# Five kinds of loads move from SyncE's queue to GpSimd's, each released by a count of split weight tiles

## The chip, the cores and the metric

One Trainium2 chip, all 8 NeuronCores, four batches of the input on each core. The time is that of the device in microseconds (us), of the slowest of the eight cores. Before the change it was 246.71 us, the median of three runs (245.41 to 247.62). A lower number is better.

## The reference

The input x has 32 batches of 128 channels by 2048 columns. Two layers follow each other, and x is added to the result:

```python
att  = softmax(gelu(gelu(cond @ W0 + b0) @ W1 + b1) @ W2 + b2)   # 8 weights for each batch
mix  = einsum('bk,koi->boi', att, weight)                         # one 128 x 128 matrix for each batch
y    = einsum('boi,bih->boh', mix, x) + (att @ bias_k)[:, :, None]
logits  = y @ W_router.T + b_router                               # 8 experts
weights = sparsemax(logits)
h    = einsum('bsd,edr->bser', y, lora_A)                         # rank 16 for each expert
out  = x + y @ W_base.T + b_base + einsum('bser,bse,ero->bso', h, weights, lora_B)
```

W_base is 2048 by 2048; all data are in float32.

## The kernel before, in words

**The algebra.** The kernel does not compute y. It multiplies x by all the weights first (lora_A, the router and W_base side by side, 2184 columns), which gives u = x W, and then multiplies u from the left with the 128 by 128 matrix mix of the batch. The bias of y comes back as the sum of each weight column times one number for each row (mixb).

**Blocks and chunks.** The 2184 columns are cut into five blocks of 438 or 436 columns (WIDTH). The depth of 2048 is cut into 16 chunks (CHUNKS) of 128. So there are 80 weight tiles (NW), each 128 by 438 or 436, and the kernel numbers them 0 to 79: tile g belongs to block g // 16 and chunk g % 16. Block 0 holds the 136 columns of lora_A and the router.

**Split precision.** Each tile of float32 is split into a high part, which ScalarE copies in the type fp32r (hi_x, hi_w), and a low part, the difference, which VectorE makes (lo_x, lo_w). A product is three matmuls: high by high, high by low and low by high (split_product). For each chunk TensorE does this for four batches, so 12 matmuls for each weight tile. VectorE also adds up the weight tiles of a block (add_w), and the semaphore w_split counts the weight tiles whose low part is done.

**Loads before.** SyncE (SP) issues all loads in one program (line 231 to 248). Weight tiles go through a ring of six raw buffers (WRAW): the load of tile g waits until tile g - 6 was split and added. The tiles of x go through a ring of four (XRAW), and the four LoRA pieces (lora_B in quarters) use the same four buffers after them, by way of load_x. Between the tiles SP issues, each after a fixed tile: the mixing weights (kern, after tile 8), the LoRA pieces (after tiles 28 to 31), the bias (bias_bc, after tile 33) and the rows of x that are added to the output (load_res, after tiles 30, 32, 48, 64 and 78, for blocks 0 to 4). The rows have two buffers, so from block 2 on load_res first waits until the outputs of the block two before have been stored; while SP waits there, the tiles behind it wait too.

**The order around the change.** Every engine has its own program, and waits are semaphores. VectorE's program has, after the sum over tile 34, the routing (route, line 445): it takes the logits and the LoRA projections of block 0, does the sparsemax and writes hw, the projections times the expert weights. Four tiles later comes hwt_lo, then the biased rows (add_agg, which is the first reader of bias_bc and of the rows) and finish. TensorE's program has, in block 1, the transposes of hw behind chunk 10 (line 678 to 681), the output products of block 0 behind chunks 12 to 15, and the spreading of the sums behind chunk 14, which waits for the first finished output. VectorE mixes the kernels (mix_kernels, first reader of kern) beside tiles 17 to 24. ScalarE's program has, behind the copy of tile 24, copy_wsum(0): it copies the spread sums of block 0 from PSUM into wsum_bc, and TensorE waits for that (free_bank, semaphore wsum_ready) before the first matmul of block 1. The copies (hi_x) of the LoRA pieces stand in ScalarE's program behind the weight tiles that LORA_AFTER names, and their splits (lo_x) in VectorE's likewise.

GpSimd only writes some constants at the start and is then idle.

Of the kernel before, what the change touches and what calls it, by code (L numbers as in the profile page):

```python
# [16 lines left out]
BATCH = ALL_BATCH // CORES  # L17
# [6 lines left out]
P = 128  # L24
# [3 lines left out]
CHUNKS = HID // P  # L28
BANK = 512
# [3 lines left out]
BLOCKS = -(-COLS // BANK)  # L33
# [4 lines left out]
BASE = [START[n] + LEAD[n] - RT for n in range(BLOCKS)]  # L38
NOUT = [WIDTH[n] - LEAD[n] for n in range(BLOCKS)]
LAST = BLOCKS - 1  # L40
NW = BLOCKS * CHUNKS
# [3 lines left out]
XRAW = 4  # L45
LORA_PIECES = DOUT // BANK
# [12 lines left out]
MIX_FROM = CHUNKS + 1  # L59


LORA_AFTER, BIAS_AFTER = 28, 33
RES_AFTER = [30] + [(n + 1) * CHUNKS for n in range(1, LAST)] + [NW - 2]

WARM_UP = 8

# [18 lines left out]
def build(nc, x_t, x_rows, w_tiles, lora_b, b_base, b_router, weight, bias_k, b2, cond_pack, out):  # L85
    with ExitStack() as ctx:
# [3 lines left out]
        def sem(name):  # L90
            return ctx.enter_context(nc.semaphore(name))
# [19 lines left out]
        res = sb("res", [P, 2, BATCH, WMAX])  # L111
        bias_bc = sb("bias_bc", [P, DOUT])
# [27 lines left out]

        x_raw_in = [sem(f"x_raw_in{s}") for s in range(XRAW)]
        w_raw_in = [sem(f"w_raw_in{s}") for s in range(WRAW)]
        x_hi_done = sem("x_hi_done")
        x_split = sem("x_split")
        w_hi_done = sem("w_hi_done")
        w_split = sem("w_split")
# [51 lines left out]
        def x_item(i):  # L198

            raw = x_raw[:, i % XRAW, :]  # L200
            if i < CHUNKS:
                return raw, x_hi[:, i, :], x_lo[:, i, :]
            cols = slice((i - CHUNKS) * BANK, (i - CHUNKS + 1) * BANK)
            return raw, b_hi[:, cols], b_lo[:, cols]
# [6 lines left out]
        @block.sync  # L211
        def _(sp):
            def load_x(i):
                if i >= XRAW:
                    sp.wait_ge(x_split, i - XRAW + 1)
                src = x_t[i, :, :] if i < CHUNKS else lora_b[:, (i - CHUNKS) * BANK:(i - CHUNKS + 1) * BANK]
                sp.dma_start(x_item(i)[0], src).then_inc(x_raw_in[i % XRAW], 16)

            def load_w(g):
                if g >= WRAW:  # L220
                    sp.wait_ge(w_split, g - WRAW + 1)
                    sp.wait_ge(wsum_added, sums_after(g - WRAW))
                sp.dma_start(w_item(g)[0], w_tiles[g // CHUNKS][g % CHUNKS, :, :]).then_inc(w_raw_in[g % WRAW], 16)  # L223

            def load_res(n):
                if n >= 2:
                    sp.wait_ge(stored[n % 2], n // 2 * BATCH * 16)
                sp.dma_start(res[:, n % 2, :, 0:NOUT[n]],
                             x_rows[:, :, BASE[n]:BASE[n] + NOUT[n]].rearrange("b p n -> p b n")).then_inc(res_in[n % 2], 16)

            for g in range(NW):
                if g < CHUNKS:
                    load_x(g)
                load_w(g)
                if g == 1:
                    sp.dma_start(pack[:, :], cond_pack).then_inc(pack_in, 16)
                if g == 3:
                    sp.dma_start(b2_bc[:, :], b2.partition_broadcast(BATCH)).then_inc(small_in, 16)
                    sp.dma_start(bk[:, :], bias_k).then_inc(small_in, 16)
                    sp.dma_start(brt_bc[:, :], b_router.partition_broadcast(P)).then_inc(small_in, 16)  # L240
                if g == 8:
                    sp.dma_start(kern[:, :, :], weight).then_inc(kern_in, 16)
                if LORA_AFTER <= g < LORA_AFTER + LORA_PIECES:
                    load_x(CHUNKS + g - LORA_AFTER)
                if g == BIAS_AFTER:
                    sp.dma_start(bias_bc[:, :], b_base.partition_broadcast(P)).then_inc(bias_in, 16)
                if g in RES_AFTER:
                    load_res(RES_AFTER.index(g))

            for n in (LAST - 1, LAST):  # L250
                for b in range(BATCH):
                    for i, (c0, c1) in enumerate(pieces(n, b)):
                        sp.wait_ge(final_done, nth(n, b) + i)
                        sp.dma_start(out[b, :, BASE[n] + c0:BASE[n] + c1], res[:, n % 2, b, c0:c1]).then_inc(stored[n % 2], 16)
            for s in range(2):
                stores = sum(len(pieces(n, b)) for n in range(s, BLOCKS, 2) for b in range(BATCH))
                sp.wait_ge(stored[s], stores * 16)
# [3 lines left out]
        def _(pool):  # L261
# [5 lines left out]
            for e in range(EXP):  # L267
                nc.gpsimd.memset(inv_k[:, e:e + 1], 1.0 / (e + 1)).then_inc(consts, 1)


        @block.scalar
        def _(act):
            def copy(dst, src):
                return nc.scalar.activation(dst, src, ACT.Copy)  # L274

            def hi_x(i):
                raw, hi, _ = x_item(i)
                act.wait_ge(x_raw_in[i % XRAW], (i // XRAW + 1) * 16)
                copy(hi, raw).then_inc(x_hi_done, 1)

            def hi_w(g):
                raw, hi, _ = w_item(g)
                act.wait_ge(w_raw_in[g % WRAW], (g // WRAW + 1) * 16)
                if g >= RING:
                    act.wait_ge(chunk_used, g - RING + 1)
                copy(hi, raw).then_inc(w_hi_done, 1)

            def hi_u(n, b):
                if n == LAST:
                    act.wait_ge(batch_done, b + 1)  # L290
                else:
                    act.wait_ge(chunk_used, (n + 1) * CHUNKS)
                if n >= 1:
                    act.wait_ge(out_done, nth(n - 1, b))
                copy(u_hi[:, b, 0:WIDTH[n]], ps[:, n % 2, b, 0:WIDTH[n]]).then_inc(u_hi_done, 1)

            def hi_wsum(n):
                act.wait_ge(wsum_added, (n + 1) * (CHUNKS - 1))
                if n >= 1:
                    act.wait_ge(wsum_spread, n)  # L300
                copy(wsum_hi[:, 0:WIDTH[n]], wsum[:, n % 2, 0:WIDTH[n]]).then_inc(wsum_hi_done, 1)

            def copy_wsum(n):
                act.wait_ge(wsum_spread, n + 1)
                if n >= 2:
                    act.wait_ge(agg_added, nth(n - 2, BATCH - 1))
                copy(wsum_bc[:, n % 2, 0:WIDTH[n]], ps[:, (n + 1) % 2, 0, 0:WIDTH[n]]).then_inc(wsum_ready, 1)

            def store(n, b):
                act.wait_ge(final_done, nth(n, b))  # L310
                act.dma_start(out[b, :, BASE[n]:BASE[n] + NOUT[n]], res[:, n % 2, b, 0:NOUT[n]]).then_inc(stored[n % 2], 16)

            def gelu(layer):
                act.wait_ge(att_mm, layer + 1)
                nc.scalar.activation(hid[:, layer, :], ps[:, 1, 0, 0:BATCH], ACT.Gelu,  # L315
                                     bias=pack[:, CP_B0 + layer:CP_B0 + layer + 1]).then_inc(att_act, 1)

            for g in range(RING):
                if g == ACT_GELU1:
                    gelu(0)  # L320
                if g == ACT_GELU2:
                    gelu(1)
                if g == ACT_EXP:
                    act.wait_ge(att_dve, 1)
                    nc.scalar.activation(lg[:, :], lg[:, :], ACT.Exp).then_inc(att_act, 1)  # L325
                hi_x(g)
                hi_w(g)

            for q in range(NW - CHUNKS):
                n, c = q // CHUNKS, q % CHUNKS  # L330
                hi_w(q + RING)
                if LORA_AFTER <= q + RING < LORA_AFTER + LORA_PIECES:
                    hi_x(CHUNKS + q + RING - LORA_AFTER)
                if c == SUM_SPLIT[n]:
                    hi_wsum(n)
                if c == SUM_COPY[n]:
                    copy_wsum(n)
                if n == 1 and c == HWT_AT - BEHIND:
                    for b in range(BATCH):
                        act.wait_ge(hwt_done, b + 1)  # L340
                        copy(hwt_hi[:, b, :], ps[:, 0, b, 0:P]).then_inc(hwt_hi_done, 1)
                for b in range(BATCH):
                    if n >= 1 and c == min((MIX0_AT if n == 1 else MIX_AT)[b] + 2, CHUNKS - 1):
                        store(n - 1, b)
                if c == U_AT[n]:
                    for b in range(BATCH):
                        hi_u(n, b)
            hi_wsum(LAST)
            hi_u(LAST, 0)
            copy_wsum(LAST)  # L350
            for b in range(1, BATCH):
                hi_u(LAST, b)
# [404 lines left out]
```

## Time and profile before

| what | value |
|---|---|
| median of three runs | 246.71 us |
| the profiled execution | 247.26 us |
| its span, slowest core (core 5) | 245.1 us |
| spans of the eight cores | 239.7 to 245.1 us |
| TensorE busy | 227.0 us (93%) |
| VectorE busy | 156.9 us (64%) |
| ScalarE busy | 75.0 us (31%) |
| GpSimd busy | 1.2 us |
| read from HBM, for each core | 29.05 MB |

The span reaches from the first to the last instruction of a core; 2.16 us of the profiled execution lie outside it. PE is TensorE, PEld its weight loads, DVE is VectorE, ACT ScalarE, POOL GpSimd and SP SyncE. A "q" behind a name means the engine's queue of instructions, where DMAs are issued. Matmuls overlap each other in the records: one lasts 0.36 us, but the next begins 0.20 us after it.

### The profile page before, as it was taken

What the parts mean: (1) busy time and instruction counts of PE and PEld (TensorE: products, weight loads), DVE (VectorE), ACT (ScalarE), POOL (GpSimd) and SP (SyncE); (2) the same over time, 40 slices, a digit from 0 to 9 for tenths busy, and PEclk for the clock granted to TensorE, in tenths of its full rate; (3) what the DMA queues carried; (4) which work ended last, traced back from release to release, by engine and by line L of the source; (5) the groups of instructions that cost most, each with busy time, mean ns of one, the idle gap of its engine ahead of it and who ended that gap; (6) DMA issues with size and microseconds to landing.
All of it is one profiled execution on the core that took longest, in us unless ns stands there. A gap on an engine that the chain in (4) does not pass through costs nothing.

```text
span 245.1 us, 3105 instructions; the slowest of 8 cores (239.7 to 245.1 us)
## 1 busy us (share of the span) xinstructions
PE 227.0 (93%) x1125; PEld 211.8 (86%) x1125; DVE 156.9 (64%) x315; ACT 75.0 (31%) x140; POOL 1.2 (0%) x15
## 2 busy tenths in 40 slices
PE   6999999999993599999999999999999999999950
PEld 4998998999993599989999999999999999999930
DVE  3599799999935998797754559744555938100120
ACT  4594965352324332402232162013225001000000
POOL 1000000000000000000000000000000000000000
PEclk9999999999998599999999999999999999999995
DMA  6799985468996264448995831566620061101110
GB/s 146 226 338 286 300 235 146 114 143 177 279 280 207 60 143 108 105 141 212 208 172 110 218 109 38 148 145 117 179 70 0 1 115 34 36 9 30 36 35 2
DMA packets 20679, 33.45 MB, mean 136 GB/s; under 512 B 2224, under 2 KB 17848, under 8 KB 20536
## 3 DMA queue, kind: packets, MB, share of 16 engines
q1 hardware_dynamic: 18936, 30.84, 49.7%
q10 hardware_dynamic: 1728, 2.41, 4.0%
q8 instruction: 9, 0.15, 0.3%
q14 instruction: 6, 0.05, 0.1%
HBM read 29.05 MB, written 4.19 MB: 136 GB/s over the span
## 4 chain that ended last, share of the span: by engine, by line
PE 61%; DVE 20%; DMA 11%; ACT 3%; SPq 1%; issue 1%; DVEq 0%
PE ps L571 20%; PE ps L572 20%; PE ps L573 20%; DMA w_raw<-in_w_tiles 8%; DVE wsum L380 5%; DVE w_lo L358 5%; DMA x_raw<-in_x_t 3%; DVE mix L436 3%; DVE x_lo L358 2%; DVE u_lo L358 1%; ACT x_hi L274 1%; ACT w_hi L274 1%; ACT L325 1%; ACT L315 1%; SPq L223 1%
## 5 line engine op out<-in xcount | busy, mean ns | idle before, releaser
L571 PE MATMUL ps<-w_hi,x_hi 128*128 128x436 f32 (+1 forms) x316 | 115.3, 365 | 0.0
L572 PE MATMUL ps<-w_lo,x_hi 128*128 128x436 f32 (+1 forms) x316 | 114.4, 362 | 0.0
L573 PE MATMUL ps<-w_hi,x_lo 128*128 128x436 f32 (+1 forms) x316 | 114.3, 362 | 0.0
L274 ACT ACTIVATE w_hi<-w_raw 128x436 fp32r<-128x436 f32 (+1 forms) x80 | 45.2, 569 | 96.4 <-PE ps L573 60.8
L358 DVE TENSOR_TENSOR w_lo<-w_raw,w_hi 128x436 fp32r<-128x436 f32 (+1 forms) x80 | 48.7, 610 | 40.1 <-ACT w_hi L274 40.1
L571 PEld LDWEIGHTS ps<-w_hi,x_hi 128*128 128x128 f32 x316 | 59.9, 190 | 3.4
L573 PEld LDWEIGHTS ps<-w_hi,x_lo 128*128 128x128 f32 x316 | 59.8, 189 | 3.6
L572 PEld LDWEIGHTS ps<-w_lo,x_hi 128*128 128x128 f32 x316 | 59.8, 189 | 3.3
L380 DVE TENSOR_TENSOR wsum<-wsum,w_raw 128x436 f32<-128x436 f32 (+1 forms) x70 | 42.5, 608 | 0.0
L274 ACT ACTIVATE u_hi<-ps 128x436 fp32r<-128x436 f32 (+1 forms) x20 | 9.3, 535 | 43.1 <-PE ps L573 41.6
L510 DVE TENSOR_TENSOR res<-ps,res 128x436 f32<-128x436 f32 (+3 forms) x21 | 11.6, 560 | 16.3 <-PE ps L573 15.7
L358 DVE TENSOR_TENSOR u_lo<-ps,u_hi 128x436 fp32r<-128x436 f32 (+1 forms) x20 | 11.1, 606 | 15.9 <-ACT u_hi L274 15.9
L358 DVE TENSOR_TENSOR x_lo<-x_raw,x_hi 128x512 fp32r<-128x512 f32 x16 | 10.9, 683 | 6.5 <-ACT x_hi L274 6.5
L274 ACT ACTIVATE x_hi<-x_raw 128x512 fp32r<-128x512 f32 x16 | 10.0, 627 | 9.4 <-DMA x_raw<-in_x_t 9.1
L501 DVE SCALAR_TENSOR_TENSOR res<-wsum_bc,mixb,res 128x436 f32<-128x436 f32 (+2 forms) x20 | 11.6, 642 | 0.2
L496 DVE TENSOR_TENSOR res<-res,bias_bc 128x1744 f32<-128x1744 f32 (+2 forms) x5 | 9.3, 1858 | 0.0
L571 PE MATMUL ps<-u_hi,mix_hi 128*128 128x436 f32 (+3 forms) x23 | 7.8, 339 | 0.5 <-DVE u_lo L358 0.5
L436 DVE SCALAR_TENSOR_TENSOR mix<-kern,att_bc,mix 128x128 f32<-128x128 f32 x28 | 8.0, 353 | 0.0
L573 PE MATMUL ps<-u_hi,mix_lo 128*128 128x436 f32 (+3 forms) x23 | 7.7, 335 | 0.0
L572 PE MATMUL ps<-u_lo,mix_hi 128*128 128x436 f32 (+3 forms) x23 | 7.7, 335 | 0.0
L572 PE MATMUL ps<-b_lo,hwt_hi 128*128 128x436 f32 (+2 forms) x20 | 7.0, 351 | 0.0
L571 PE MATMUL ps<-b_hi,hwt_hi 128*128 128x436 f32 (+2 forms) x20 | 7.0, 351 | 0.0
(84 smaller groups left out, 91.2 us busy)
## 6 DMA issues: line engine op xcount, KB each, us to landing
w_raw<-in_w_tiles SPq DMA_DIRECT2D x48, 218.0 KB, 4.2
w_raw<-in_w_tiles SPq DMA_DIRECT2D x32, 219.0 KB, 5.1
x_raw<-in_x_t SPq DMA_DIRECT2D x16, 256.0 KB, 5.7
res<-in_x_rows SPq DMA_DIRECT2D x3, 872.0 KB, 6.6
out<-res SPq DMA_DIRECT2D x7, 218.0 KB, 4.5
x_raw<-in_lora_b SPq DMA_DIRECT2D x4, 256.0 KB, 6.7
bias_bc<-in_b_base SPq DMA_DIRECT2D x1, 1024.0 KB, 13.2
res<-in_x_rows SPq DMA_DIRECT2D x1, 876.0 KB, 12.4
```

The lines of the kernel that those rows point to most:

```text
L223: sp.dma_start(w_item(g)[0], w_tiles[g // CHUNKS][g % CHUNKS, :, :]).then_inc(w_raw_in[g % WRAW], 16)
L274: return nc.scalar.activation(dst, src, ACT.Copy)
L315: nc.scalar.activation(hid[:, layer, :], ps[:, 1, 0, 0:BATCH], ACT.Gelu, bias=pack[:, CP_B0 + layer:CP_B0 + layer + 1]).then_inc(att_act, 1)
L358: return nc.vector.tensor_tensor(out=out, in0=a, in1=hi.bitcast(F32), op=ALU.subtract)
L380: nc.vector.tensor_tensor(out=total, in0=w_item(g - 1)[0] if c == 1 else total, in1=w_item(g)[0], op=ALU.add)\
L436: nc.vector.scalar_tensor_tensor(out=mix[:, b, :], in0=kern[:, k, :], scalar=coef, in1=mix[:, b, :], op0=ALU.mult, op1=ALU.add).then_inc(m ...
L496: nc.vector.tensor_tensor(out=rows, in0=rows, in1=bias, op=ALU.add).then_inc(res_biased, 1)
L501: nc.vector.scalar_tensor_tensor(out=rows, in0=wsum_bc[:, n % 2, LEAD[n]:WIDTH[n]], scalar=mixb[:, b:b + 1], in1=rows, op0=ALU.mult, op1=A ...
L510: nc.vector.tensor_tensor(out=rows, in0=ps[:, bank_set, b, LEAD[n] + c0:LEAD[n] + c1], in1=rows, op=ALU.add)\
L571: mm(dst, a_hi, m_hi, start=start, stop=False)
L572: mm(dst, a_hi, m_lo, start=False, stop=False)
L573: return mm(dst, a_lo, m_hi, start=False, stop=stop)
```

## The change

The loads of the mixing weights, the bias, the four LoRA pieces and the rows of x are taken out of SP's program and put into GpSimd's, in this order: mixing weights, bias, LoRA pieces, rows of blocks 0 to 4. Each of the first eight waits until so many weight tiles have been split (w_split): 7 for the mixing weights, 17 for the bias, 22 to 25 for the LoRA pieces, 27 and 37 for the rows of blocks 0 and 1. The rows of blocks 2 to 4 wait only for the stores, as before. The LoRA pieces get a semaphore each, for which ScalarE now waits. SP's program keeps the x tiles, the weight tiles, the small inputs and the last stores. What is loaded, and every computing instruction, stays.

```diff
-LORA_AFTER, BIAS_AFTER = 28, 33
-RES_AFTER = [30] + [(n + 1) * CHUNKS for n in range(1, LAST)] + [NW - 2]
+LORA_AFTER, BIAS_AFTER = 22, 17
+KERN_AFTER, ROWS_AFTER = 7, [27, 37]
...
+        lora_in = [sem(f"lora_in{i}") for i in range(LORA_PIECES)]
...
-                if g == 8:
-                    sp.dma_start(kern[:, :, :], weight).then_inc(kern_in, 16)
-                if LORA_AFTER <= g < LORA_AFTER + LORA_PIECES:
-                    load_x(CHUNKS + g - LORA_AFTER)
-                if g == BIAS_AFTER:
-                    sp.dma_start(bias_bc[:, :], b_base.partition_broadcast(P)).then_inc(bias_in, 16)
-                if g in RES_AFTER:
-                    load_res(RES_AFTER.index(g))
...
+            def load_lora(i):
+
+                col = i * BANK
+                pool.wait_ge(x_split, CHUNKS + i - XRAW + 1)
+                pool.dma_start(x_item(CHUNKS + i)[0], lora_b[:, col:col + BANK]).then_inc(lora_in[i], 16)
+
+            def load_rows(n):
+
+                if n >= 2:
+                    pool.wait_ge(stored[n % 2], n // 2 * BATCH * 16)
+                pool.dma_start(res[:, n % 2, :, 0:NOUT[n]],
+                               x_rows[:, :, BASE[n]:BASE[n] + NOUT[n]].rearrange("b p n -> p b n")).then_inc(res_in[n % 2], 16)
+
+            pool.wait_ge(w_split, KERN_AFTER)
+            pool.dma_start(kern[:, :, :], weight).then_inc(kern_in, 16)
+            pool.wait_ge(w_split, BIAS_AFTER)
+            pool.dma_start(bias_bc[:, :], b_base.partition_broadcast(P)).then_inc(bias_in, 16)
+            for i in range(LORA_PIECES):
+                pool.wait_ge(w_split, LORA_AFTER + i)
+                load_lora(i)
+            for n in range(BLOCKS):
+                if n < 2:
+                    pool.wait_ge(w_split, ROWS_AFTER[n])
+                load_rows(n)
...
-                act.wait_ge(x_raw_in[i % XRAW], (i // XRAW + 1) * 16)
+                if i < CHUNKS:
+                    act.wait_ge(x_raw_in[i % XRAW], (i // XRAW + 1) * 16)
+                else:
+                    act.wait_ge(lora_in[i - CHUNKS], 16)
```

LORA_AFTER is also read by the programs of ScalarE and VectorE (lines 332 and 532), which place the splitting of LoRA piece i behind tile LORA_AFTER + i. With the new value of 22 the four splits stand behind tiles 22 to 25 there, where they stood behind tiles 28 to 31.

## Rows read from the trace of the kernel before

**Rows 1.** the page, busy time by engine and the granted clock in 40 slices

```profile
PE 227.0 (93%) x1125; PEld 211.8 (86%) x1125; DVE 156.9 (64%) x315; ACT 75.0 (31%) x140; POOL 1.2 (0%) x15
...
PEclk9999999999998599999999999999999999999995
```

**Rows 2.** spans and mean granted clock, core 4

```profile
core 4: 244.7 us, clock 0.974
```

**Rows 3.** waits of core 4: total us, times, longest

```profile
PE ps L681 <- DVE hw L484: 5.9, 1, 5.9
```

**Rows 4.** chain of waits, core 5: start us, us, what

```profile
63.11 13.10 DMA w_raw<-in_w_tiles
```

**Rows 5.** tile w_raw, core 5: issue times in ns; landing of its loads

```profile
L223 SPq DMA_DIRECT2D w_raw<-in_w_tiles x80: 327/328/1956, 1.2 to 174.7; - x80
...
DMA to landing us min/median/max: 2.4/4.5/13.1
```

**Rows 6.** timeline of SP's queue, core 5: start us, us, line, transfer

```profile
50.76 0.43 SPq L217 DMA_DIRECT2D x_raw<-in_lora_b  x1
```

**Rows 7.** the page, DMA issues: count, KB each, us to landing

```profile
x_raw<-in_lora_b SPq DMA_DIRECT2D x4, 256.0 KB, 6.7
bias_bc<-in_b_base SPq DMA_DIRECT2D x1, 1024.0 KB, 13.2
```

**Rows 8.** timeline of DVE, core 4

```profile
47.93 0.61 DVE L358 TENSOR_TENSOR w_lo<-w_raw,w_hi 128x438 fp32r<-128x438 f32 x1
...
50.03 0.61 DVE L358 TENSOR_TENSOR w_lo<-w_raw,w_hi 128x438 fp32r<-128x438 f32 x1
...
70.96 0.61 DVE L358 TENSOR_TENSOR w_lo<-w_raw,w_hi 128x436 fp32r<-128x436 f32 x1 [0.98 <-ACT w_hi L274]
...
76.04 0.61 DVE L358 TENSOR_TENSOR w_lo<-w_raw,w_hi 128x436 fp32r<-128x436 f32 x1 [3.94 <-ACT w_hi L274]
```

**Rows 9.** stretches, core 5: length, PE, PEld, DVE, ACT, POOL, clock, DMA share, GB/s

```profile
40.00:50.00 10.00, 10.00 (x52) 9.43 (x51) 10.00 (x29) 4.63 (x10) 0.00 (x0) 1.00 0.49 132
76.00:78.00 2.00, 0.00 (x0) 0.00 (x0) 1.17 (x3) 1.74 (x4) 0.00 (x0) 1.00 0.68 249
80.00:82.00 2.00, 0.00 (x0) 0.00 (x0) 1.83 (x9) 0.00 (x0) 0.00 (x0) 0.50 0.03 10
```

**Rows 10.** timeline of PE, core 4

```profile
42.98 0.36 PE L571 MATMUL ps<-w_hi,x_hi 128*128 128x438 f32 x1
...
75.22 0.36 PE L573 MATMUL ps<-w_hi,x_lo 128*128 128x438 f32 x1
81.45 1.12 PE L681 MATMUL ps<-ident,hw 128*128 128x128 f32 x4 [5.87 <-DVE hw L484]
...
88.50 0.30 PE L571 MATMUL ps<-u_hi,mix_hi 128*128 128x302 f32 x1
```

**Rows 11.** timeline of PE, core 5

```profile
82.25 1.12 PE L681 MATMUL ps<-ident,hw 128*128 128x128 f32 x4 [6.37 <-DVE hw L484]
...
88.82 0.30 PE L571 MATMUL ps<-u_hi,mix_hi 128*128 128x302 f32 x1
```

**Rows 12.** timeline of PE, core 3

```profile
83.00 1.11 PE L681 MATMUL ps<-ident,hw 128*128 128x128 f32 x4 [6.79 <-DVE hw L484]
...
91.05 0.30 PE L571 MATMUL ps<-u_hi,mix_hi 128*128 128x302 f32 x1
```

**Rows 13.** timeline of ACT, core 4

```profile
46.17 0.52 ACT L274 ACTIVATE wsum_bc<-ps 128x438 f32<-128x438 f32 x1
...
56.19 0.63 ACT L274 ACTIVATE b_hi<-x_raw 128x512 fp32r<-128x512 f32 x1 [0.84 <-DMA x_raw<-in_lora_b]
```

**Rows 14.** tile x_raw, core 5: the splits of the LoRA pieces, ns min/median/max

```profile
L358 DVE TENSOR_TENSOR b_lo<-x_raw,b_hi x4: 690/691/693, 63.0 to 67.9; 128x512 fp32r<-128x512 f32 x4
```

**Rows 15.** timeline of SP's queue, core 4: first LoRA piece

```profile
51.63 0.43 SPq L217 DMA_DIRECT2D x_raw<-in_lora_b  x1
```

**Rows 16.** timeline of ACT, core 5: first LoRA copy

```profile
54.25 0.63 ACT L274 ACTIVATE b_hi<-x_raw 128x512 fp32r<-128x512 f32 x1 [0.76 <-DMA x_raw<-in_lora_b]
```

More of the change, by code:

```diff
@@ L215, in load_x @@
                     sp.wait_ge(x_split, i - XRAW + 1)
-                src = x_t[i, :, :] if i < CHUNKS else lora_b[:, (i - CHUNKS) * BANK:(i - CHUNKS + 1) * BANK]
-                sp.dma_start(x_item(i)[0], src).then_inc(x_raw_in[i % XRAW], 16)
+                sp.dma_start(x_item(i)[0], x_t[i, :, :]).then_inc(x_raw_in[i % XRAW], 16)
             def load_w(g):
@@ L223, in load_w @@
                 sp.dma_start(w_item(g)[0], w_tiles[g // CHUNKS][g % CHUNKS, :, :]).then_inc(w_raw_in[g % WRAW], 16)
[L225 to L229, printed above, removed]
             for g in range(NW):
```

## The prediction

> **What bounds the kernel now.** I read the page first: TensorE (PE) is busy 227.0 of 245.1 us, and its granted clock dips once, in slices 13 and 14 [rows 1]. The cores come next: core 4, with 244.7 us, is within 0.4 us of the slowest [rows 2]; I work on it because the change hurts it most, as shown below. Its waits name one large PE wait behind the start, 5.9 us for hw, the result of the routing on VectorE (DVE) [rows 3]. Elsewhere PE issues a matmul each 0.20 us without a gap, so a load is worth only what it does to a wait of PE.
>
> The chain of waits of core 5 shows why hw is late: tile 34, behind which the routing stands in DVE's program, was issued at 63.11 us and took 13.10 us to land [rows 4], where the median tile takes 4.5 [rows 5]. In front of it SP had put, from 50.76 us on, the four LoRA pieces, rows of two blocks and the bias [rows 6]; the bias alone is 1,024 KB [rows 7]. DVE on core 4 idles 0.98 + 3.94 = 4.9 us for tiles 33 and 34 [rows 8]. After the idle time the granted clock is 0.50 (the 1.2 GHz level) where it was 1.00 up to 78 us [rows 9]. From the transposes of hw to the first output product are 4.8 us of matmuls (24 at 0.20) and 0.4 of transposes at full clock, 5.2; measured are 7.05 on core 4 [rows 10], 6.57 on core 5 [rows 11], 8.05 on core 3 [rows 12]. So such a stop costs 1.4 to 2.9 us of clock on top. On core 4 the stop costs 81.45 - 75.42 = 6.0, plus 1.85, together 7.9 us.
>
> **What the change removes.** Bias and rows of block 1 leave the queue ahead of tiles 33 and 34; the bias goes at tile 16's split, about 39 us, and in 40 to 50 us DMA is only half used (0.49, [rows 9]). If that were all, the stop would shrink from 6.0 to 6.0 - 4.9 = 1.1 us with no fall of the clock: 7.9 - 1.1 = 6.8 us gained.
>
> **What it adds.** LORA_AFTER becomes 22, and the constant also places the splits of the pieces in the programs of ScalarE (ACT) and DVE. Behind its copy of tile 22 ACT now waits for piece 0, behind tile 23 for piece 1, behind tile 24 for piece 2. But piece i is released only when DVE has split tile 21 + i, and ACT is ahead of DVE: on core 4 it copies tile 24 by 46.2 us, while tile 21 is split only at 47.93 + 0.61 = 48.5 [rows 8, 13]. So ACT stops at about 44 us and waits for loads that nobody has issued. What is queued behind it: the copies of tiles 23 and on, and, behind piece 2, copy_wsum(0), the copy of block 0's sums out of PSUM, now at 46.17 [rows 13]. PE waits for exactly that copy (free_bank, wsum_ready) before its first matmul of block 1. Two chunks behind the spreading of the sums, PE is there at 42.98 + 24 x 0.20 = 47.8 us [rows 10]. It will find no copy.
>
> How long? Let L be the time from a release to the landing of a piece. Piece 0 lands at 48.5 + L. Then in a row: ACT's copy 0.63, DVE's split of the piece 0.69, four mixing ops 1.05, the split of tile 23 0.61, 3.0 us together (the mixing is what a split and a sum, 0.5 each, leave of the 2.10 between two splits, [rows 8]; the piece's two from [rows 13, 14]). Only this split releases piece 2, so it lands at 48.5 + 3.0 + 2L = 51.5 + 2L; its copy 0.63 and copy_wsum 0.52 give 52.7 + 2L. Piece 1, released at 50.6, is not later: 50.6 + L, with ACT's two copies behind it, precedes the second landing.
>
> L is not in the trace for a load that GpSimd issues; bounds by the nearest rows: the quickest weight tile, 2.4 us, from below [rows 5]; LoRA's median in the crowd, 6.7, plus SP's longest issue, 1.96, from above [rows 5, 7]. The nearest: first LoRA pieces, in a quiet queue, 51.63 to 56.19 on core 4, 4.6, and 50.76 to 54.25 on core 5, 3.5, both with ACT waiting for the landing [rows 6, 13, 15, 16]. I take their mean, 4.0, plus 1.0 for GpSimd's issue, the middle of 0 and 1.96: L = 5.0. The Trainium skill, DMA: Bandwidth & Descriptors, section Specifications, states about 1 us to the first byte on GpSimd's path against 0.6 on SyncE's; by its 0.4 in place of my 1.0 the estimate would be 1.2 us lower.
>
> PE resumes at 52.7 + 10.0 = 62.7 instead of 47.8, a stop of 14.9 us, and the clock falls as in the other stop: 2.2, the middle of 1.4 and 2.9.
>
> *The wait for hw then.* DVE is held by piece 0 for L - 1.9 (release to its own arrival: sum and split and sum of tile 22 and the mixing between) and by piece 2 for L + 0.6 - 3.2, together about 5.5 us, but PE comes to the transposes 17.1 us later than now, at 92. The routing needs PE's low products behind chunk 22, about 82, and takes 4.3 us: hw at 86 to 87, in time. All 7.9 us of the old stop go.
>
> *The rest.* The mixing weights go out some 3 us later, with about 20 us until DVE reads them: 0. The rows of block 1 are released by tile 36 and read in block 2: 0. Blocks 2 to 4 no longer stop SP, but no PE wait stood behind that: 0. The bias at 39 us can delay tiles 22 to 24 by its own time (1,024 KB at the 249 GB/s of a crowded stretch are 4.1 us, [rows 9]), and ACT, waiting until 53 in any case, covers it: 0. GpSimd has nothing else to do behind its 1.2 us of memsets.
>
> **Sum**, core 4: 244.7 + 14.9 + 2.2 - 7.9 = 253.9. The same steps leave every other core below it, core 5 by less than 1 us. The profiled execution took 247.26 us for 245.1, 2.16 around the span: 256.1. It lay 0.55 above the median of 246.71, so the median goes to **255.5 us**.
>
> **Rivals.** *A, forecast*, 80%: the stop of PE at block 1, with L between 3.5 and 7.0. Each microsecond of L counts twice: 255.5 - 3.0 = 252.5 and 255.5 + 4.0 = 259.5; 0.8 of clock beyond each end gives 251.7 to 260.3.
>
> *B, faster*, 5%: ACT is not held, because the pieces are there, or copy_wsum is not behind them. Then only the gain is left: 246.7 - 6.8 = 239.9. It decides at 52.7 + 2L below 47.8, which no positive L gives; it needs my reading of the order to be wrong. For it: the crowd at tile 34 really goes.
>
> *C, no change*, 4%: a short stop (L near the lower bound 2.4, and no loss of clock) against the gain: 255.5 - 5.2 - 2.2 = 248.1. Against it: 9.7 us of idle PE (52.7 + 4.8 - 47.8) without a fall of the clock, where 6 us of it halved the clock. The skill, in the page named, section Issuing engines are not separate DMA queues, has all three issuers share 16 engines and save only issue time; were the queue the only thing changed, its answer would be 246.7 too. What counts here is who releases what, not the engine.
>
> *D, much slower*, 11%: GpSimd's loads are slow, L at 8.7 or more, which adds 2 x 3.7 = 7.4: 262.9, and L = 10 gives 265.5. DVE is busy 10.00 of 10 us at 40 to 50 [rows 9]. If GpSimd's issue must wait for a gap of DVE, L grows by a DVE op each time. The skill, SBUF — State Buffer, section SBUF: two separate sides, has GpSimd locked out from writing descriptors while DVE runs an op in a two-port mode; of DVE's ops between the releases none reads like one, only the cast of mix_hi (0.43 us) behind piece 2, which no run here shows.
>
> **Numbers.** The range is 251.7 to 260.3, the whole of A; B, C and D stay out with 20%. A measurement of this kernel tells about 1% (2.5 us) from no change; slower by more holds for A and D, 0.91; same is C, 0.04; faster B, 0.05.
>
> **What would show it.** Right: PE's largest wait is the first matmul of block 1 behind ACT's copy into wsum_bc, 12 to 18 us, with granted clock 0.50 at its end; ACT waits for lora_b twice, for pieces 0 and 2; copy_wsum at about 62; no wait for hw; tile 34 lands in 4 to 7 us. Wrong: copy_wsum before 50 us; a wait for hw above 2 us; or pieces 0 and 2 that land within 3 us or after 8.

## The result and the profile after

| kernel | median, us | runs | against the kernel before |
|---|---|---|---|
| before, beside the changed kernel | 247.17 | 4 (245.41 to 247.71) | |
| changed | 253.9 | 4 (253.69 to 255.35) | 1.0291, 95% interval 1.0228 to 1.0355 |

The changed kernel is slower, by 2.7% by the medians of the table and by 2.9% against the 246.71 us on record ahead of the change. Two more executions of it took 252.49 and 255.02 us. The forecast was 255.5 with a range of 251.7 to 260.3. In some executions the cores of one die (0 to 3 or 4 to 7) ran at a lower granted clock and took longer, whatever the kernel, so the times below are those of the other executions, and for e7 and e8, where it was cores 0 to 3 every time, I read the spans of cores 4 to 7. On another chip (run e5 below) the same kernel took 256.78 against 247.81, with a ratio on record of 1.0405 (1.0334 to 1.0477). The two intervals just overlap, so a loss larger by one per cent there is likely but not certain. The forecast of 8.8 us lies between the two losses by the medians, 6.7 and 9.0 us.

The profiled execution took 255.35 us, with a span of 253.6 on cores 4 and 5. I follow core 4, as in the prediction. First the page of the changed kernel: busy time of TensorE (PE) and its neighbours, the granted clock in 40 slices of 6.3 us, and two kinds of DMA issue (count, KB each, us to landing).

```profile
PE 226.9 (89%) x1125; PEld 211.0 (83%) x1125; DVE 157.4 (62%) x315; ACT 74.6 (29%) x140; POOL 8.3 (3%) x26
...
PEclk9999999965799999999999999999999999999995
...
bias_bc<-in_b_base POOLq DMA_DIRECT2D x1, 1024.0 KB, 9.0
x_raw<-in_lora_b POOLq DMA_DIRECT2D x4, 256.0 KB, 4.5
```

PE has the same work as before, 226.9 us against 227.0 [rows 1]; the difference is idle time. The dip of the clock has moved from slices 13 and 14 to slices 9 to 11. Bias and LoRA pieces land faster than before, 9.0 and 4.5 us against 13.2 and 6.7 [rows 7]. Judged by its transfers alone, the change would be a success.

Waits of core 4 (engine, line, what it waited for: total us, times, longest):

```profile
DVE w_lo L372 <- ACT w_hi L285: 35.1, 27, 2.1
...
PE ps L585 <- ACT wsum_bc L285: 13.4, 1, 13.4
ACT b_hi L285 <- DMA x_raw<-in_lora_b: 11.8, 4, 4.4
...
DVE b_lo L372 <- ACT b_hi L285: 4.8, 3, 3.0
DVE low L473 <- PE ps L587: 4.8, 1, 4.8
```

The 5.9 us in which PE waited for hw, the result of the routing, [rows 3] have no counterpart. In its place stands one wait of 13.4 us on ScalarE's (ACT's) copy into wsum_bc. ACT itself waited four times, 11.8 us in all, for LoRA pieces. VectorE (DVE) now waits for PE before the routing (the row of `low`), where PE used to wait for DVE.

Now the same core in order of time. First GpSimd (POOL), then DVE, then ACT, then PE (start us, busy us, engine, line, operation, and in brackets the idle time before it and what ended it):

```profile
48.19 0.54 POOL L260 DMA_DIRECT2D x_raw<-in_lora_b  x1 [8.99 <-DVE w_lo L372]
50.30 0.54 POOL L260 DMA_DIRECT2D x_raw<-in_lora_b  x1 [1.56 <-DVE w_lo L372]
56.05 0.54 POOL L260 DMA_DIRECT2D x_raw<-in_lora_b  x1 [5.21 <-DVE w_lo L372]
```

```profile
47.29 0.61 DVE L372 TENSOR_TENSOR w_lo<-w_raw,w_hi 128x438 fp32r<-128x438 f32 x1
...
53.49 0.69 DVE L372 TENSOR_TENSOR b_lo<-x_raw,b_hi 128x512 fp32r<-128x512 f32 x1 [2.96 <-ACT b_hi L285]
54.10 1.13 DVE L450 SCALAR_TENSOR_TENSOR mix<-kern,att_bc,mix 128x128 f32<-128x128 f32 x4
55.15 0.61 DVE L372 TENSOR_TENSOR w_lo<-w_raw,w_hi 128x438 fp32r<-128x438 f32 x1
...
84.99 0.69 DVE L498 TENSOR_TENSOR hw<-low,wts 128x512 f32<-128x512 f32 x1
```

```profile
47.87 0.57 ACT L285 ACTIVATE w_hi<-w_raw 128x438 fp32r<-128x438 f32 x1 [6.32 <-DMA w_raw<-in_w_tiles]
52.83 0.63 ACT L285 ACTIVATE b_hi<-x_raw 128x512 fp32r<-128x512 f32 x1 [4.39 <-DMA x_raw<-in_lora_b]
53.36 0.55 ACT L285 ACTIVATE w_hi<-w_raw 128x438 fp32r<-128x438 f32 x1
56.16 0.63 ACT L285 ACTIVATE b_hi<-x_raw 128x512 fp32r<-128x512 f32 x1 [2.24 <-DMA x_raw<-in_lora_b]
56.69 0.55 ACT L285 ACTIVATE w_hi<-w_raw 128x438 fp32r<-128x438 f32 x1
60.22 0.63 ACT L285 ACTIVATE b_hi<-x_raw 128x512 fp32r<-128x512 f32 x1 [2.98 <-DMA x_raw<-in_lora_b]
60.76 0.52 ACT L285 ACTIVATE wsum_bc<-ps 128x438 f32<-128x438 f32 x1
```

```profile
47.61 0.36 PE L587 MATMUL ps<-w_hi,x_lo 128*128 128x438 f32 x1
61.42 0.70 PE L585 MATMUL ps<-w_hi,x_hi 128*128 128x438 f32 x1 [13.45 <-ACT wsum_bc L285]
...
66.90 0.36 PE L585 MATMUL ps<-w_hi,x_hi 128*128 128x438 f32 x1
...
91.57 0.60 PE L695 MATMUL ps<-ident,hw 128*128 128x128 f32 x4
...
96.81 0.30 PE L585 MATMUL ps<-u_hi,mix_hi 128*128 128x302 f32 x1
```

Read across the four: DVE finishes tile 21 at 47.29 + 0.61 = 47.90, and only then does GpSimd issue piece 0, at 48.19. ACT has copied tile 22 by 48.4 (not by 44, as forecast, since it waited 6.32 us for the tile) and stands still until that piece is there, at 52.83. DVE's program has the split of piece 0 and four mixing operations ahead of tile 23, so it idles 2.96 us for ACT's copy of the piece and splits tile 23 at 55.15 to 55.76. Only then does GpSimd issue piece 2, at 56.05. That piece is there at 60.22, and the copy into wsum_bc, queued right behind it, starts at 60.76. PE has been waiting since its last matmul of block 0, started at 47.61.

Stretches of core 4 around the stop (stretch, its length, busy us and instructions of PE, PEld, DVE, ACT and POOL, granted clock, DMA share, GB/s):

```profile
47.80:61.40 13.60, 0.17 (x1) 0.01 (x1) 8.82 (x23) 3.93 (x8) 2.16 (x4) 0.69 0.62 156
61.40:67.00 5.60, 5.58 (x16) 5.12 (x17) 5.53 (x14) 3.44 (x8) 0.51 (x1) 0.52 0.40 108
67.00:76.00 9.00, 9.00 (x47) 8.51 (x46) 9.00 (x19) 4.20 (x9) 0.26 (x1) 1.00 0.90 201
```

Behind the stop the granted clock is 0.52, close to the 1.2 GHz level, and then 1.00 (2.4 GHz). From 61.42 to 66.90 us PE starts 15 matmuls in 5.48 us, where 15 at 0.20 are 3.0.

**The account of core 4.** PE's last matmul starts at 244.30 where it started at 235.99, 8.3 us later. The stop is 61.42 - 47.81 = 13.6, the clock behind it 5.48 - 3.0 = 2.5; the remainder, 16.1 - 8.3 = 7.8, is what came back from the old stop. Read directly it is nearly the same: the 5.9 us of waiting are gone, and from the transposes to the first output product are 96.81 - 91.57 = 5.2 us instead of 7.05 [rows 10], together 7.7. From the start of the last matmul to the end are 9.3 us instead of 8.7, which makes the span 253.6 - 244.7 = 8.9 longer; I did not follow these 0.6 us.

### The profile page after: what moved, and what is told of

Same layout as the page of the kernel before. It is cut to its first block, busy times and chain, and to the rows that moved or that the text cites. A ratio compares the mean times of both kernels' runs of the same rounds, so it can differ in the third digit from the quotient of the medians.

```text
span 253.6 us, 3109 instructions; the slowest of 8 cores (248.3 to 253.6 us)
## 1 busy us (share of the span) xinstructions
PE 226.9 (89%) x1125; PEld 211.0 (83%) x1125; DVE 157.4 (62%) x315; ACT 74.6 (29%) x140; POOL 8.3 (3%) x26
## 4 chain that ended last, share of the span: by engine, by line
PE 70%; issue 14%; DMA 5%; DVE 4%; ACT 2%; SPq 1%; POOL 1%; DVEq 0%; POOLq 0%
PE ps L585 23%; PE ps L586 23%; PE ps L587 23%; DMA x_raw<-in_x_t 3%; DMA x_raw<-in_lora_b 2%; DVE w_lo L372 1%; DVE wsum L394 1%; DVE x_lo L372 1%; SPq L223 1%; ACT L329 1%; SPq L217 0%; ACT x_hi L285 0%; POOL x_raw L260 0%; DVE res L524 0%; PE ps L622 0%
## 5 line engine op out<-in xcount | busy, mean ns | idle before, releaser
L585 PE MATMUL ps<-w_hi,x_hi 128*128 128x436 f32 (+1 forms) x316 | 116.1, 367 | 14.7 <-ACT wsum_bc L285 13.4
L372 DVE TENSOR_TENSOR w_lo<-w_raw,w_hi 128x436 fp32r<-128x436 f32 (+1 forms) x80 | 48.5, 608 | 35.2 <-ACT w_hi L285 35.1
L372 DVE TENSOR_TENSOR x_lo<-x_raw,x_hi 128x512 fp32r<-128x512 f32 x16 | 10.9, 683 | 5.3 <-ACT x_hi L285 5.0
L266 POOL DMA_DIRECT2D res<-in_x_rows x5 | 3.8, 757 | 116.7 <-DMA out<-res 89.6
```

Of the source, the lines that this page charges most:

```text
L266: pool.dma_start(res[:, n % 2, :, 0:NOUT[n]], x_rows[:, :, BASE[n]:BASE[n] + NOUT[n]].rearrange("b p n -> p b n")).then_inc(res_in[n % 2], 16)
L372: return nc.vector.tensor_tensor(out=out, in0=a, in1=hi.bitcast(F32), op=ALU.subtract)
L585: mm(dst, a_hi, m_hi, start=start, stop=False)
```

## The experiments

Theory T: the time is lost because the constant that moves the LoRA loads also moves their splits on ACT and DVE ahead of block 0's copy of the sums, and each piece is released by a split that itself waits for an earlier piece. Rivals: the loads are slow because GpSimd issues them; the earlier bias or rows crowd out the weight tiles; the copy alone, with no chain of loads ahead of it, is what matters. "Late splits" below is this edit of the changed kernel, in both the programs of ACT and DVE:

```
+LORA_SPLIT = 28
...
-                if LORA_AFTER <= q + RING < LORA_AFTER + LORA_PIECES:
-                    hi_x(CHUNKS + q + RING - LORA_AFTER)
+                if LORA_SPLIT <= q + RING < LORA_SPLIT + LORA_PIECES:
+                    hi_x(CHUNKS + q + RING - LORA_SPLIT)
```

e1 to e4 ran on another chip, from which no time of the kernel before can be used. I read them against the 247.17 and 253.9 us above; between chips the median of the kernel before differs by 2 us (245.85 to 247.81), so differences of that size say nothing here.

**e1: late splits.** The loads stay at tiles 22 to 25 on GpSimd.

> The changed kernel, but the splits of the LoRA pieces on ScalarE and VectorE stand behind tiles 28 to 31 again; GpSimd's loads and their release counts stay. Theory (the place of the splits costs the time): the stop before block 1 is gone, and the crowd ahead of tile 34 stays away, so the time goes from 253.9 to 238.5 to 241.5 us, PE's wait for hw is 0 to 1.5 us. Rival (loads issued by GpSimd are what costs): the time stays above 250 us. Rival (the two effects are one, no gain without the early LoRA splits): about 247 us.

Measured: 240.35, 241.34 and 241.94 us, 12.6 below the changed kernel and 5.8 below the kernel before. PE's 13.4 us wait is gone, with nothing changed in the queues, and PE waits for hw on no core. What is left is up to 3.1 us on the same copy, on core 4 (taken up with f1 and f2). This is the undoing that T asked for, and the rival of slow loads from GpSimd asked for more than 250.

**e2: the kernel before with every load still on SP, at the new places, and late splits.**

```
-LORA_AFTER, BIAS_AFTER = 28, 33
-RES_AFTER = [30] + [(n + 1) * CHUNKS for n in range(1, LAST)] + [NW - 2]
+LORA_AFTER, BIAS_AFTER = 27, 22
+LORA_SPLIT = 28
+RES_AFTER = [32, 42] + [(n + 1) * CHUNKS for n in range(2, LAST)] + [NW - 2]
```

> The kernel before, all loads on SP's queue, only placed among the tiles where the changed kernel's counts would release them: bias after tile 22, LoRA pieces after tiles 27 to 30, rows of blocks 0 and 1 after tiles 32 and 42; splits behind tiles 28 to 31 as before. Theory (release times matter, not the issuing engine): within 1 us of the run with GpSimd's queue and late splits, 238.5 to 242. Rival (a second queue is what helps, because bulk loads then share instead of standing in front): the wait for hw stays at 3 us or more, 244 to 247.

The mixing weights and the rows of blocks 2 to 4 stay where the kernel before has them. Measured: 240.49, 241.1 and 243.76 us, a median of 241.1 beside the 241.34 of e1, and PE waits for hw on no core. So the gain that the change was able to bring is had without GpSimd. The places count, not the issuer.

**e3: the changed kernel with the copy ahead of all LoRA splits.**

```
-SUM_COPY = [8] + [14] * LAST
+SUM_COPY = [5] + [14] * LAST
```

> The changed kernel, with only the copy of block 0's spread sums moved from behind tile 24 to behind tile 21 on ScalarE, ahead of the first LoRA piece. Theory (PE stands for this copy alone, and the pieces hold VectorE besides): the 13.4 us stop before block 1 is gone; VectorE still loses 4.8 us to the pieces (2.96 + 0.54 + 1.27), so hw comes 4.8 us late against the chance of a full gain and PE waits there 5 to 6 us with a fall of the clock: 245 to 248 us. Rival (nothing else is wrong with the early splits): 239 to 241 us. Rival (the copy is not what PE waits for): 253 to 255.

Measured: 244.33 and 244.66 us, just under the range that I expected. One number moved, and by the medians 9.4 us are gone. The delay in ACT and DVE is still there; PE meets it later and in two smaller parts. Waits of core 5 in e3 (total us, times, longest):

```profile
PE ps L695 <- DVE hw L498: 2.8, 1, 2.8
PE ps L585 <- DVE u_lo L372: 2.6, 2, 2.1
```

Stretches of core 5 in e3 around the two (columns as above):

```profile
60.00:66.00 6.00, 4.46 (x23) 3.85 (x21) 5.60 (x13) 4.24 (x10) 0.07 (x1) 1.00 0.34 89
66.00:72.00 6.00, 5.46 (x30) 4.93 (x31) 6.00 (x12) 2.17 (x5) 0.70 (x1) 1.00 0.89 224
72.00:80.00 8.00, 6.26 (x32) 5.58 (x30) 6.89 (x25) 3.40 (x6) 0.00 (x0) 1.00 0.72 183
80.00:86.00 6.00, 4.89 (x27) 4.66 (x28) 5.97 (x17) 2.72 (x8) 0.76 (x1) 1.00 0.28 54
```

PE is idle for 0.5 to 1.7 us in each of them, and the granted clock stays at 1.00 through all four. So it does on cores 2 and 3, but not on the other five, where it falls after the first of the two stops. Core 4 of e3, its stretches and its timeline of PE (the products of u and mix for the routing, which wait for u_lo, the low part of u, then the tiles again):

```profile
60.00:66.00 6.00, 4.19 (x21) 3.59 (x20) 5.93 (x14) 4.67 (x11) 0.49 (x1) 1.00 0.33 98
66.00:72.00 6.00, 5.88 (x22) 5.47 (x23) 6.00 (x13) 1.65 (x4) 0.28 (x1) 0.56 0.89 204
```

```profile
66.12 0.33 PE L585 MATMUL ps<-u_hi,mix_hi 128*128 128x136 f32 x1 [1.93 <-DVE u_lo L372]
...
68.56 0.67 PE L585 MATMUL ps<-w_hi,x_hi 128*128 128x438 f32 x1
...
73.41 0.44 PE L586 MATMUL ps<-w_lo,x_hi 128*128 128x438 f32 x1
```

From 68.56 to 73.41 PE starts 13 matmuls in 4.85 us, where 13 at 0.20 are 2.6: behind a stop of 1.9 us the clock costs another 2.2. The wait on hw is back, with 1.1 to 2.9 us on six of the eight cores instead of the 5 to 6 expected, because DVE reaches the routing late and PE no longer comes as late as in the changed kernel. That fits the other half of the prediction, by which the old stop vanished in the changed kernel since PE came later; the bias that no longer stood ahead of tile 34 is the other reason, as e1 and e2 show, where PE is not late and waits for hw on no core.

**e4 and e6: GpSimd made slower.** Ahead of each LoRA load GpSimd does three (e4) or six (e6) memsets of a tile that nothing reads, each waited for:

```
+                for k in range(6):
+                    nc.gpsimd.memset(idle[:, :], 0.0).then_inc(idled, 1)
+                    pool.wait_ge(idled, 6 * i + k + 1)
```

> The changed kernel with three memsets of 128x448 on GpSimd, each waited for, ahead of the load of each LoRA piece, so each piece lands some 1.6 us later. Theory (pieces 0 and 2 follow each other in the chain to the copy, so the delay counts twice): 3.2 us more, 256.5 to 258. Rival (one piece alone sets the stop): 1.6 us more, 255 to 256. Rival (the stop has another cause): 253.9 as before.

Measured, e4: 254.34, 255.61 and 257.39 us; PE's stop 15.0 us on the mean of the cores against 13.2 in the changed kernel. The median lies in the range of the rival with one load, and by the time alone e4 settles nothing. Each piece was issued 1.8 us later, but from GpSimd's first instruction for the pieces to the end of the copy it was only 2.1 us more (means of the cores, 15.07 against 12.98), because the four pieces landed 0.7 to 0.9 us sooner after their issue. Two loads in the chain give 2 x 1.8 less the 1.3 by which pieces 0 and 2 landed sooner, 2.3; one load gives 1.8 - 0.7 = 1.1. So the traces speak for two. Whether the sooner landing came from the other chip or from the memsets was left to e5.

**e5: the changed kernel again, as the base of e6 to e8.**

> The changed kernel once more, as the base of the three beside it on this chip. Both theories: 253.7 to 255.4 us, PE's stop on the wsum copy 11.5 to 13.9 us over the cores (mean 13.2). It tells how long a LoRA piece takes from its issue on GpSimd to the end of its load on this chip: if 4.6, 5.2, 4.1 and 4.1 us for pieces 0 to 3, the shorter 4.0, 4.3, 3.4 and 3.3 us of the run with three memsets came from the memsets (GpSimd busy just before the issue); if these are also near 3.4 to 4.3, it was the other chip.

Measured: 256.49, 256.78 and 257.56 us, beside 247.81 (244.97 to 247.97, 7 runs) of the kernel before. From issue to ACT's use the pieces took 4.45, 5.28, 3.96 and 3.93 us on the mean of the cores, as in the changed kernel on the first chip (4.62, 5.18, 4.08, 4.07). So these two chips don't differ in it, which speaks for the memsets; but in e6, on this chip and with twice the memsets, piece 1 landed 1.8 us sooner, pieces 0 and 3 0.4 and piece 2 not at all (4.02, 3.50, 3.94 and 3.48). Why, no run here tells. The time is 1 to 2 us above the top of what I expected, while PE's stops, 10.9 to 13.6 us, are no longer; the granted clock over the whole span is lower on this chip, 0.922 to 0.954 against 0.954 to 0.969.

> The changed kernel with six waited memsets of GpSimd (twice the three of the earlier run) ahead of each LoRA load: each piece is issued some 3.2 us later after its release. Theory (two loads, those of pieces 0 and 2, stand one behind the other in the chain to the wsum copy): the copy ends 2 x (3.2 - 0.7) to 2 x 3.2 = 5.0 to 6.4 us later than in the changed kernel beside it, PE's stop is 18 to 20 us, the time 259 to 262 us. Rival (only one load is in the chain): 2.5 to 3.2 us later, 256.5 to 258 us. Rival (the queue's loads are not in the chain at all): no change.

Measured, e6: 262.71, 262.89 and 264.13 us, by the medians 6.1 above e5, and PE's stop 16.6 to 19.0 us (259 to 262 and 18 to 20 were expected). Core 0 of e6, the timelines of GpSimd and of ACT, and the waits of PE:

```profile
48.45 3.12 POOL L263 MEMSET idle<- 128x448 f32 x6 [9.45 <-DVE w_lo L377]
51.86 0.54 POOL L265 DMA_DIRECT2D x_raw<-in_lora_b  x1 [0.30 <-POOL idle L263]
```

```profile
68.19 0.52 ACT L290 ACTIVATE wsum_bc<-ps 128x438 f32<-128x438 f32 x1
```

```profile
PE ps L590 <- ACT wsum_bc L290: 18.6, 1, 18.6
```

Each piece leaves 51.86 - 48.45 = 3.4 us later. From GpSimd's first instruction for the pieces to the end of the copy it takes 18.83 us on the mean of the cores, against 12.68 in e5: 6.15 more. Twice 3.4, less the 0.45 by which pieces 0 and 2 together landed sooner, is 6.35. The rival with one load in the chain asked for 2.5 to 3.2. Two loads stand behind one another between the release and the copy.

**e7 and e8: what is left of the stop in e1.** e7 is late splits with `SUM_COPY = [5] + ...`; e8 is late splits with the bias released by 20 split tiles instead of 17:

```
-LORA_AFTER, BIAS_AFTER = 22, 17
+LORA_AFTER, BIAS_AFTER = 22, 20
```

> The changed kernel with the LoRA splits back behind tiles 28 to 31 (LORA_SPLIT = 28, the loads stay at 22 to 25) and block 0's wsum copy behind tile 21 in place of tile 24. Theory: late splits alone gave 240.4 to 241.9 us with PE still stopped up to 3.1 us on core 4 because the bias load holds up tiles 22 to 24 and the copy stands behind tile 24; with the copy ahead of them this stop goes, and the time is 238 to 240 us. Rival (the stop only moves to tiles 22 to 24 themselves, w_lo or w_hi of block 1, since the late tiles are needed anyway): 240.5 to 242 us.

> Late splits (LORA_SPLIT = 28) with the copy where it was, behind tile 24, and the bias load released by 20 split tiles in place of 17. Theory: the tiles 22 to 24 are then loaded ahead of the bias, the wsum copy no longer waits for them, and the later tiles 25 to 27 are needed late enough: 238 to 240 us, no PE stop on the copy over 0.5 us. Rival (the bias now holds up the LoRA pieces, released at 22 to 25, or the tiles behind them): the stop turns up at the hardware weights or at block 1's tiles, 240 to 243 us.

The medians, 245.46 and 245.5 us against the 247.81 of the kernel before, do not show the 238 to 240 that I expected. On cores 4 to 7 the spans are 232.8 to 236.6 us (e7) and 234.3 to 238.7 (e8), beside 253.2 to 254.1 in e5. In neither does any core wait for the copy. Either edit removes the last of this stop; which is better these runs don't tell. Moving the bias alone (e8) shows that it is the bias that holds up the tiles ahead of the copy.

**f1 to f4: two by two, on one chip.** Kernel before beside them: 245.85 us (245.06 to 248.21, 7 runs). f1 is e1 again and f3 is e2 again; f2 is e7 again, and f4 is f3 with the early copy.

> First of four side by side on one chip, two by two: who issues the loads (GpSimd or SP, at the same places in the order of tiles) and where block 0's wsum copy stands (behind tile 24 or behind tile 21). This one: GpSimd's queue, copy behind tile 24, LoRA splits behind tiles 28 to 31. Both theories: 240 to 242 us on an even chip; PE stops of 0.4 to 3.1 us on the wsum copy on some cores.

> GpSimd's queue, copy behind tile 21, late splits. Theory: the stops on the copy are gone and the slowest core is 1 to 2 us earlier than with the copy behind tile 24: 238.5 to 240.5 us. Rival (the span is set by other cores' tile waits and the copy's stop is worth nothing): equal within 0.5 us.

> All loads on SP's queue at the same places, copy behind tile 24, late splits. Theory (the change's effect is the order of work, not the queue that issues): within 1.5 us of the GpSimd kernel with the copy there, 240 to 243 us. Rival (SP's issues in line with the tiles cost, or GpSimd's longer way costs): apart by over 2 us.

> All loads on SP's queue at the same places, copy behind tile 21, late splits. Theory: within 1.5 us of the GpSimd kernel with that copy, 238.5 to 241 us. Rival: apart by over 2 us, in the same direction as the pair with the copy behind tile 24.

| | copy behind tile 24 | copy behind tile 21 |
|---|---|---|
| GpSimd issues | f1: 240.39 (239.38 to 242.22), ratio 0.9781 (0.9711 to 0.985) | f2: 239.0 (238.85 to 239.61), ratio 0.9723 (0.9657 to 0.9788) |
| SP issues | f3: 243.46 (241.78 to 244.46), ratio 0.989 (0.9818 to 0.9963) | f4: 239.44 (238.59 to 239.94), ratio 0.973 (0.9673 to 0.9788) |

f2 has the lowest median of this study, 6.85 us below the kernel before. With the early copy the queue makes no difference that can be measured (0.4 us). With the late copy SP's version is 3.1 us behind, more than the 1.5 I expected; the rival wanted the same gap in both columns, and that fell too. The gap is not steady: e1 and e2, the same two kernels on another chip, were 0.2 us apart. Here is core 4 of f1 and then core 5 of f3, each with the timeline of the queue that issues the bias, the timeline of ACT, and the wait of PE:

```profile
39.27 0.55 POOL L273 DMA_DIRECT2D bias_bc<-in_b_base  x1 [18.40 <-DVE w_lo L373]
```

```profile
47.58 0.57 ACT L286 ACTIVATE w_hi<-w_raw 128x438 fp32r<-128x438 f32 x1 [4.90 <-DMA w_raw<-in_w_tiles]
49.53 1.16 ACT L286 ACTIVATE w_hi<-w_raw 128x438 fp32r<-128x438 f32 x2 [1.39 <-DMA w_raw<-in_w_tiles]
50.60 0.52 ACT L286 ACTIVATE wsum_bc<-ps 128x438 f32<-128x438 f32 x1
```

```profile
PE ps L586 <- ACT wsum_bc L286: 3.1, 1, 3.1
```

```profile
41.24 0.42 SPq L247 DMA_DIRECT2D bias_bc<-in_b_base  x1
```

```profile
50.32 1.11 ACT L275 ACTIVATE w_hi<-w_raw 128x438 fp32r<-128x438 f32 x2 [4.54 <-DMA w_raw<-in_w_tiles]
51.33 0.52 ACT L275 ACTIVATE wsum_bc<-ps 128x438 f32<-128x438 f32 x1
```

```profile
PE ps L572 <- ACT wsum_bc L275: 3.6, 1, 3.6
```

In the 8 to 9 us after the bias is issued ACT waits 4.5 to 4.9 us for weight tiles that were issued beside it, and the copy stands behind tile 24. In f3 the bias is issued 2 us later, between the loads of tiles 22 and 23, and the copy comes 0.7 us later; whether this is the whole of the 3.1 us was not tested. In f1 five cores wait 0.6 to 3.1 us on the copy, 9.4 in all; in f3 five cores wait 1.7 to 3.6, 15.1 in all; in e2, the kernel of f3, five wait 0.4 to 3.3, 8.6 in all. In f2 and f4 none does. The timeline of ACT on core 4 of f2, and the granted clock from the page of f2 (its slowest core):

```profile
43.21 0.54 ACT L286 ACTIVATE wsum_bc<-ps 128x438 f32<-128x438 f32 x1 [2.24 <-PE ps L623]
```

```profile
PEclk9999999999999999999999999999999999999995
```

ACT is now ahead: it waits 2.24 us for PE's spreading of the sums, and the granted clock is 0.9 or more in every slice but the last. PE's waits for the split tiles themselves (w_lo) are still there, up to 2.3 us on one core of f2.

## Why the prediction was right, and where its steps missed

- **The chain on core 4.** Release of piece 0: 48.5 forecast, 47.9 measured. First L: 5.0 against 52.83 - 47.90 = 4.9. From the use of piece 0 to the release of piece 2: 3.0 against 55.76 - 52.83 = 2.9. Second L: 5.0 against 60.22 - 55.76 = 4.5. Copies: 1.15 against 1.1. End of the copy: 62.7 against 61.3. The small errors all have one sign, so the stop was 13.6 instead of 14.9. That the span of core 4 came within 0.3 us all the same (253.9 forecast, 253.6 measured) is in part luck: the stop was 1.3 too long, and the clock, the old stop and the 0.6 us at the end that nobody had in the sum make up for most of it. e6 shows the structure, two loads in a row; e1 shows that the position of the splits makes it; e3 that the copy is what PE waits for.
- **L.** Taking the quiet-queue rows and adding 1.0 for GpSimd gave 5.0; 4.9 and 4.5 came, with two errors that offset each other. The rows of 4.6 and 3.5 us run from the start of SP's issue and so hold the issue already. Read in the same way, from the start of GpSimd's issue, the pieces took 52.83 - 48.19 = 4.6 and 60.22 - 56.05 = 4.2, where the mean was 4.0; from the release to the issue were 0.3, not 1.0. The rule of the Trainium skill (DMA: Bandwidth & Descriptors, section Specifications) of about 1 us to the first byte against 0.6 gave an estimate of 4.4 for L, so 8.8 for the two loads; 9.4 were measured and 10.0 forecast, as near from below as from above. On the slowest cores of f2 and f4 the medians from issue to landing are 4.8 us for GpSimd and 4.7 for SP; over all cores the medians spread from 4.3 to 5.7 and from 4.1 to 5.9, so these runs can't show a difference of 0.4.
- **The clock.** 2.2 forecast, 2.5 measured. That a stop of 1.1 us, the rest of the old one, would leave the clock alone had no row behind it, and in e3 the clock of core 6 fell after a stop of 1.19.
- **The old stop.** All 7.9 us were to go, and 7.7 to 7.8 came back. (The 6.0 in it, the distance of two starts, holds 0.2 of a matmul; the wait is 5.87.) hw was forecast ready at 86 to 87 with PE there at 92; it was ready at 84.99 + 0.69 = 85.7 and PE transposed it at 91.57.
- **The bias.** Costed at 0, "ACT, waiting until 53 in any case, covers it". ACT did wait 6.32 us for tile 22, and DVE was not held by it, so the 0 stood. But the cover's price if it goes should have been in the text: e1 and f1 took the cover away, and it was up to 3.1 us of PE on one core, 1.4 us of the median (f1 against f2, whose runs overlap).
- **Signs that missed.** ACT was to wait for pieces 0 and 2; it waited for all four. The prediction's own numbers gave this: with L = 5.0 piece 1 lands at 55.6, and ACT is done with piece 0 and tile 23 at 54.7. It cost nothing, since piece 2 came later. Tile 34 was to land in 4 to 7 us; it lands faster, as the tiles issued from 70 to 76 us on core 4 show:

```profile
DMA to landing us min/median/max: 2.7/3.3/4.0
```

- **The rivals.** B named 6.8 us as the gain without the new stop; f2 measured 6.85, but it took two edits that the change does not have, and e1, with the splits alone, gave 5.8, f1 5.5. C (a short stop) and D (L above 8.7) fell with L = 4.9 and 4.5. For D, GpSimd's four issues took 0.537 to 0.542 us, the first of them beside a busy DVE; on core 4 of f2 DVE was busy for 7.00 of 7.00 us from 48 to 55, and the four issues in that stretch took 0.539 to 0.544. The rule of the Trainium skill (SBUF — State Buffer, section SBUF: two separate sides) that a DVE operation in a two-port mode locks GpSimd out of writing descriptors stays open here, as the operation that the prediction named for it did not run beside an issue: the cast at 62.66 us falls between the issues at 59.38 and 66.49.
- **The median.** The forecast carried the profiled execution's distance to its median over, 0.55 us; this time the profiled one lay 1.45 above. By its own span plus 1.75 around it the profiled execution took 255.35, against 256.1 in the sum.

## What to carry to other kernels

When a constant moves a load, look for every other place that reads it: here it also moved two in-order programs' waits, and a load that must wait for a split, which itself waits for the load before it, puts its landing time into the path once for every link. Ask of each wait what is queued behind it, and put what another engine needs (the copy out of PSUM) ahead of waits for data that nobody needs yet. A transfer that is free beside one stop of an engine is not free once that stop is mended, so a 1 MB load goes where no tile with a deadline is near.

## What the runs showed that I had not expected

- Loads issued by GpSimd landed as fast as SP's: on the slowest cores 256 KB in 4.8 and 4.7 us (f2 and f4), and the bias of 1,024 KB in 8.4 and 8.7 us. GpSimd's issue took 0.54 us for 256 KB, SP's issues of the same pieces on core 5 of f3 0.41 to 0.43 with one of 1.07.
- The same pair of kernels differed by 6.7 us on one chip and by 9.0 on another, with stops of PE of 11.5 to 13.9 us and of 10.9 to 13.6; on the second the granted clock was lower over the whole span.
- Short stops can cost the clock too, and the length of the stop does not tell when. In e3 each PE stopped for 1.2 to 2.3 us between 64 and 67 us, for u_lo. The granted clock then fell to 0.50 or close to it on five cores (stops of 1.19, 1.48, 1.93, 2.09 and 2.27 us) and stayed at 1.00 on three (1.28, 2.08 and 2.10). What sets the two apart no run here shows. The 6 us stop of the kernel before [rows 9] and the 13.6 us stop of the changed kernel halved it.
